# Stage B of a two-layer graph network: earlier loads of edge names, and a third chunk whose shared rows are carried

### What does this kernel compute?

```python
h = relu(layernorm(x));  agg = segment_sum(h[src], dst) / max(degree, 1)
x = x + agg @ W_l.T + h @ W_r.T
h = relu(layernorm(x));  agg = segment_sum(edge_attr, src)       # one row for each edge, summed by its source node
h = bn(silu(concat([h, agg]) @ W1 + b1)); h = bn(silu(h @ W2 + b2))   # bn over all nodes
x = x + h @ W3 + b3
```

### What was edited?

The first two chunks of a round were already served by carried rows from the last chunk of the round before; now the third is too, so `carried_3` has three matrices for each parity instead of two, the comparison covers 384 elements instead of 256, and `edge_product` has a fourth carrying matmul in each round. The third chunk's scatter no longer waits for the last scatter of the round before; the fourth does. The names of round r + 4 are loaded once the first scatter of round r has landed, no longer after the last one has. To make room, `w2s`, `b3b` and the statistics share one tile with `carried_3`, and the bias row b3b is loaded at the start of stage C instead of at the start of the kernel.

```diff
-        w2 = sb("w2", [P, D]); w3 = sb("w3", [P, D]); w2s = sb("w2s", [P, D])
-        b3b = sb("b3b", [P, D])
+        w2 = sb("w2", [P, D]); w3 = sb("w3", [P, D])
+        stats_place = sb("stats_place", [P, 12 * (RF + 1) + 2 * D])
+        w2s = stats_place[:, 12 * (RF + 1):12 * (RF + 1) + D]
+        b3b = stats_place[:, 12 * (RF + 1) + D:]
...
-        bst = sb("bst", [P, 2 * (RF + 1), 6])
+        bst = stats_place[:, 0:12 * (RF + 1)].rearrange("p (a s) -> p a s", s=6)
...
-        carried_3 = [bst[:, :, :].rearrange("p a s -> p (a s)")[:, k * 2 * P:(k + 1) * 2 * P]
-                     .rearrange("p (c q) -> p c q", q=P) for k in range(2)]
+        late_carry = 12 * (RF + 1) + 2 * D - 3 * P
+        assert late_carry >= 3 * P
+        carried_3 = [stats_place[:, at:at + 3 * P].rearrange("p (c q) -> p c q", q=P) for at in (0, late_carry)]
...
-            def load_b_edges(i, par, tail, spill, held=False):
+            def load_b_names(i, par):
+
+                if i:
+                    sp.wait_ge(*spread(par, i - 1))
+                sp.dma_start(halves[par], src_halves[2 * i + par]).then_inc(B["row_loaded"][par], 16)
+
+            def load_b_edges(i, par, tail, spill):
 
                 r = 2 * i + par
                 p = EDGE_TAIL if tail else P
-                if type(i) is not int or i:
-                    sp.wait_ge(*spread(par, i - 1))
-                if held:
-                    sp.wait_ge(*two_ago(s_end2, par, i - 1, 16))
-                sp.dma_start(halves[par], src_halves[r]).then_inc(B["row_loaded"][par], 16)
                 sp.wait_ge(*two_ago(B["summed"], par, i))
...
@@ def step_b
                         load_b_y(n, *third)
+                    if n == 0 and 2 * (i + 2) + par <= RF:
+                        load_b_names(i + 2, par)
...
-                if type(i) is not int or 2 * (i + 2) + par <= RF:
-                    load_b_edges(i + 2, par, type(i) is int and i + 2 == IT, 0, held=True)
+                if 2 * (i + 2) + par <= RF:
+                    load_b_edges(i + 2, par, i + 2 == IT, 0)
...
@@ stage C, after its first loads
+            sp.dma_start(b3b[:, :], b3.partition_broadcast(P)).then_inc(s_w, 16)
...
@@ def scatter_b
-                    if k > 1 and j == 2:
+                    if k > 1 and j == 3:
                         pool.wait_ge(*last(s_end2, par, i, 16))
...
@@ def compare_carry
-                    carried_3[par][:, :, 0:p], psN[par][:, 0:2, 0:p], names[:, 0, ROWS - 1:ROWS],
-                    alone[:, before, 1:2].unsqueeze(2).broadcast_to([P, 2, p]), ALU.is_equal, ALU.mult,
+                    carried_3[par][:, :, 0:p], psN[par][:, 0:3, 0:p], names[:, 0, ROWS - 1:ROWS],
+                    alone[:, before, 1:2].unsqueeze(2).broadcast_to([P, 3, p]), ALU.is_equal, ALU.mult,
...
@@ def edge_product
-                    taken_over = [] if carry is None or j > 1 else [(carried_3[par][:, j, :], ROWS - 1)]
+                    taken_over = [] if carry is None or j > 2 else [(carried_3[par][:, j, :], ROWS - 1)]
```

More of the change, by code:

```diff
@@ L696, in _ @@
                 sp.wait_ge(*this(s_sc1, par, IT - 2, 64))
+                load_b_names(0, par)
                 load_b_edges(0, par, False, 0)
@@ L700, in _ @@
             for par in range(2):
+                load_b_names(1, par)
                 load_b_edges(1, par, False, 0)
@@ L998, in add_bias_g @@
                     .then_inc(A["normed"][par], 1)
+            pool.wait_ge(s_w, 16 * 13)
             for i in range(3):
@@ L1014, in _ @@
                 act.dma_start(vecs[:, k:k + 1], column(v)).then_inc(s_w, 16)
-            act.dma_start(b3b[:, :], b3.partition_broadcast(P)).then_inc(s_w, 16)
             act.wait_ge(s_set, 1)
@@ L1146, in body_b @@
                     copy_v_b(*ahead[:3], ahead[4])
-            act.wait_ge(s_w, 16 * 13)
+            act.wait_ge(s_w, 16 * 12)
             for par in range(2):
@@ L1632, in _ @@
             count_edges(IT, 0, True)
-            pe.wait_ge(s_w, 16 * 13)
+            pe.wait_ge(s_w, 16 * 12)
             def transposes(t, ps_t, tail):
```

### What did one profiled run look like?

The page is one execution under the profiler, slowest core; times in us unless marked ns, Lnnn a source line. Parts: engine busy times, 40 slices in busy tenths (PEclk is TensorE's granted clock), DMA queues, the critical chain, the costliest instruction groups (busy, mean ns, idle before and its releaser), DMA issues.

```text
span 1411.5 us, 22965 instructions
## 1 busy us (share of the span) xinstructions
PE 1033.7 (73%) x5520; PEld 746.0 (53%) x5520; DVE 1067.8 (76%) x4687; ACT 858.0 (61%) x1688; POOL 882.1 (62%) x625
## 2 busy tenths in 40 slices
PE   0026767766676666666798899889878888999875
PEld 0025545555554544554565656556546675447765
DVE  2119888888877666765999999989955878787755
ACT  1017767777675565552788788878874546669610
POOL 7757887888888888876777787777770000002443
PEclk9978998999999998898899999999989999999999
DMA  9956888887776666666999999999978995216999
GB/s 353 394 218 158 220 208 211 214 182 153 173 167 133 137 154 148 135 145 155 223 236 245 236 256 244 248 229 244 234 182 278 363 316 175 89 60 245 406 407 366
DMA packets 195454, 315.41 MB, mean 223 GB/s; under 512 B 22704, under 2 KB 74326, under 8 KB 192288
## 3 DMA queue, kind: packets, MB, share of 16 engines
q1 hardware_dynamic: 127576, 266.55, 55.1%
q0 software_dynamic: 62720, 38.57, 22.6%
q10 hardware_dynamic: 5064, 9.29, 1.9%
HBM read 163.49 MB, written 150.84 MB: 223 GB/s over the span
## 4 chain that ended last, share of the span: by engine, by line
DMA 27%; POOL 26%; issue 25%; PE 12%; DVE 3%; SPq 3%; another core or an unknown queue 1%; ACT 1%; POOLq 0%; DVEq 0%; ACTq 0%
POOL acc L939 15%; DMA acc<-zT,target_b 8%; POOL acc L960 7%; DMA acc<-tabs,target_b 7%; DMA zT<-x_dram 7%; PE ps L1784 6%; POOL xin L917 4%; DMA xin<-acc 2%; PE ps L1748 1%; PE ps L1751 1%; PE ps L1645 1%; PE ps L1754 1%; DMA acc<-zT,tabs 1%; DMA res<-acc 1%
## 5 line engine op out<-in xcount | busy, mean ns | idle before, releaser
L1645 PE MATMUL ps<-zT 128*128 128x512 f32 (+5 forms) x784 | 263.4, 484 | 164.3 <-issue 87.6
L939 POOL DMA_INDIRECT acc<-zT,tabs x196 | 316.8, 1616 | 84.0 <-issue 62.9
L1645 PEld LDWEIGHTS ps<-zT 128*128 128x128 f32 (+1 forms) x784 | 159.8, 210 | 290.3 <-issue 179.8
L1397 DVE BATCH_NORM_STATS2 zT<-zT 128x6 f32<-128x128 f32 (+1 forms) x384 | 79.6, 279 | 149.1 <-DMA zT<-in_x_dram 101.6
L960 POOL DMA_INDIRECT acc<-zT,target_b x100 | 156.1, 1561 | 44.6 <-issue 23.7
L960 POOL DMA_INDIRECT acc<-tabs,target_b x96 | 150.8, 1571 | 45.6 <-issue 20.3
L917 POOL DMA_INDIRECT xin<-in_x_dram,tabs x140 | 143.5, 1025 | 42.6 <-issue 41.5
L1039 ACT ACTIVATE hT<-ps 128x1024 f32<-128x1024 f32 (+1 forms) x100 | 100.1, 1003 | 66.4 <-PE ps L1637 29.9
L1523 DVE BATCH_NORM_STATS2 bst<-zT (+1 forms) x168 | 107.2, 682 | 18.5 <-ACT zT L1183 17.3
L1637 PE MATMUL ps<-ident,zT 128*128 128x128 f32 (+1 forms) x784 | 111.5, 288 | 7.6 <-ACT zT L1031 7.2
L1306 DVE SCALAR_TENSOR_TENSOR zT<-ps,src_tab,zT 128x128 f32<-128x128 f32 (+1 forms) x196 | 95.3, 543 | 26.7 <-PE ps L1690 22.8
(11 more groups left out here) (202 smaller groups left out, 2277.8 us busy)
## 6 DMA issues: line engine op xcount, KB each, us to landing
acc<-zT SPq DMA_DIRECT2D x12, 2112.0 KB
acc<-bst SPq DMA_DIRECT2D x48, 528.0 KB
zT<-acc SPq DMA_DIRECT2D x97, 256.0 KB
zT<-in_x_dram SPq DMA_DIRECT2D x48, 512.0 KB
zT<-x_dram SPq DMA_DIRECT2D x42, 512.0 KB, 10.0
out_dram<-zT SPq DMA_DIRECT2D x42, 512.0 KB, 10.6
zT<-row_dram SPq DMA_DIRECT2D x49, 256.0 KB
x_dram<-xin SPq DMA_DIRECT2D x49, 256.0 KB
```

The lines of the kernel that those rows point to most:

```text
L939: pool.indirect_dma_start(acc1, bass.IndirectOffsetOnAxis(ap=target_a[:, k, j:j + 1], axis=0), v[:, j, :], None, compute_op=ALU.add).then_ ...
L1645: ins = nc.tensor.matmul(psA[:, 0:j + 1, 0:p], t[0:p, j, :], same[0:p, par, at:at + j + 1, 0:p], start=(j == ROWS - 1), stop=(j == 0))
```

### How long did it take before?

| | before |
|---|---|
| time, median of 3 | 1404.14 us (1395.74 to 1410.16) |
| profiled execution | 1413.22 us, span 1411.5 us |
| VectorE busy, whole span | 1067.8 us (76%) |
| TensorE busy, whole span | 1033.7 us (73%) |
| GpSimd busy, whole span | 882.1 us (62%) |
| GpSimd scatters of stage B, L960 | 156.1 + 150.8 us, 1561 and 1571 ns each |
| chain that ended last | DMA 27%, POOL 26%, issue 25%, PE 12% |

### Did it help?

Change in run time: -0.41%.

The changed kernel took 1393.97 us (median of 20 runs, 1387.08 to 1402.95) against 1400.72 us before (20 runs, 1394.46 to 1410.16): the medians differ by 6.75 us. The ratio is 0.9959, 95% interval 0.9941 to 0.9976, that is 3.4 to 8.3 us less. The profiled execution after took 1390.34 us with a span of 1388.5 us.

The account below looks back on a forecast made before the run. VectorE's floor in stage B, 7.52 us a round rising to 7.65 against 7.89, was taken to allow at most 11 us; some 0.15 us a round, 7 us off 1404.14, gave 1397 us, range 1386 to 1410.

Parts of the forecast that it names:

- two loosened waits: Stage B: TensorE waits 28.5 us for names, VectorE behind it 17.4; GpSimd waits 27.5 + 16.7 us for earlier scatters.
- Only part of the landing waits end at the third scatter: Stage B, GpSimd: of some 27 us of waits beyond its usual gap, only part end at the third chunk.
- The strongest counter-case: Stage B: full DMA engines set the landings, waits reappear at another semaphore, 0.13 us a round stays, 6 us; kernel 1410 us.
- 0.13 us a round: VectorE, stage B: the carried comparison grows from 256 to 384 elements, 0.48 to 0.61 us, over 47 rounds 6 us.
- the cap on the gain: Stage B: rounds of 7.89 us against VectorE's floor of 7.65 allow at most 0.24 us x 47 rounds = 11 us.
- The 0.15 us a round: Stage B: the expected gain in each round, 7 us in all, below the most that can be won.
- its move to cost nothing visible: Bias load: moving it was claimed to cost nothing visible; no size was given.

### Why was the prediction right in its sum, and where its steps missed?

**The main cause.** The gain came from GpSimd's scatters in stage B: the third scatter of each round no longer waits until the last one of the round before has landed. Two kernels that differ in this wait alone took 1392.50 and 1400.98 us. The stretches of stage B split accordingly: in the four traces with the wait (the kernel before, the bias load moved alone, the names early alone, and all the added work with both old waits), the first to the last scatter took 395.4 to 399.9 us; in the four without it, 389.5 to 393.7 us. The means are 397.6 and 391.6 us, a difference of 6.0 us, beside 6.75 us in the measured times.

**Which wait pays.** The prediction counted two loosened waits, GpSimd's and TensorE's wait for names (28.5 us, and VectorE behind it 17.4 us). This step failed for the names. With the earlier load alone TensorE's wait for names fell to 1.1 us, but its wait for the edge rows, which are loaded after the last landing of a round as before, rose from 3.1 to 27.3 us; VectorE's wait stayed at 16.5 us, and the time was 0.9978 of before with an interval that holds 1. With the third scatter freed and the names still late, VectorE's wait fell to 6.6 us and the time to 0.9915. Both loads hang on the landings of the scatters, so loading one of them earlier moved the wait to the other. That the interval of the earlier names alone reaches 0.9952 leaves room for a small share of theirs.

**Only part of the landing waits end at the third scatter.** This held. GpSimd's idle time beyond its gap of 0.30 us, worked out from the starts and durations of the scatters of 40 rounds (the fifth to the forty-fourth), was 12.6 us ahead of the third scatter in the profile before and 0.2 us after. But the first two scatters of a round, which still wait for landings, went from 5.0 + 3.5 us to 11.1 + 7.6 us. So 10 of 12.4 us came back one or two scatters later in this pair of profiles. The profile before is, however, the extreme of its kind: in the other three with the wait, the idle time ahead of the third scatter was 6.3 to 7.1 us. Over the four traces with the wait and the four without it, it fell from 8.2 to 0.2 us on average while that ahead of the first two rose from 14.3 to 16.4 us, so about a quarter came back. At all scatters it was 22.7 and 16.8 us: 5.9 us less, again the size of the measured gain. The strongest counter-case, that waits reappear at another semaphore and the kernel takes 1410 us, took place in this quarter; it didn't take the whole gain.

The Trainium skill's page "DMA: Bandwidth & Descriptors", under "Two DMAs through the same engine are not ordered", says that the completion semaphore is the order a kernel has and that the issuing engine should wait on it before a dependent transfer. What such a wait costs, the trace shows: in the kernel after a scatter takes 3.2 to 7.7 us from issue to landing, median 5.2. The third scatter waited for the one three places ahead of it, which at the bare spacing of 1.55 + 0.30 us starts 5.6 us earlier, about one landing; the fourth, which has the wait now, is four places behind, 7.4 us, and its idle time stayed at 0.2 us. No run here leaves out such a wait where rows are shared. Carrying the shared rows takes the third scatter's dependence away instead of waiting for it.

**The price on VectorE.** The sum charged 0.13 us a round, 6 us in all, and took VectorE's new floor of 7.65 us a round as the cap on the gain. The size was right (612 instead of 480 ns for the wider comparison). As long as the scatters wait, the charge is not seen: with all the added work and both old waits the kernel took 0.9985 of before, 1.1 us slower at the upper end of the interval, and VectorE has waits into which this work goes. Over forty rounds (from its fourth to its forty-fourth comparison over 512 elements) it idled 11.9 to 18.4 us in the four traces with the wait, least in the one with the added work. The cap held: in these forty rounds a round on VectorE took 7.92 us before and 7.71 after, and its idle time fell from 16.2 to 4.1 us. So behind the change VectorE is close to setting the pace itself. One more small comparison, on top of the kernel with the third scatter freed and the names late, added 6.1 us of work over forty rounds; 1.5 us of it lengthened them, and the time was 1393.28 us against 1392.50. What still more work there would cost, no run shows.

The Trainium skill's page "Perfetto Trace Analysis", under "Identifying the Most-Contended Engine", names the engine with the highest occupancy and says to optimise it first. By that rule VectorE would be first here, 98 us of 100 in one window before against 77 for GpSimd; the measurement decides otherwise, as 8.5 us came from one wait on GpSimd with no work taken off VectorE, and VectorE's idle time went with it. GpSimd's records leave out a gap of 0.30 us ahead of each scatter; four scatters with it take 4 x (1.55 + 0.30) = 7.4 us, and by the starts of the scatters 14 of the 48 full rounds after took 7.4 to 7.5 us.

**The size.** 7 us were forecast and 6.75 measured. The 0.15 us a round behind the 7 us were chosen between nothing and the cap of 0.24 us, not added up from the waits. That they came out so close is in part luck, and no evidence for the names, which were counted in and added nothing that shows.

**The bias load.** The prediction took its move to cost nothing visible. This held: alone it gave 1.0006, interval 0.9985 to 1.0028.

### What carries over to other kernels?

- When several waits shrink together, the trace can't say which one paid. Put one back alone: here a single line, the wait of the third scatter, was worth 8.5 us, while a names wait of 28.5 us, taken away alone, came back as a wait of 27.3 us for the next load.
- An engine whose busy share is below the others can still set the pace when each of its instructions has a fixed gap and waits for transfers of its own. Add the gap before comparing floors, count what comes back at the next wait that is still there, and look at how little idle time the fuller engine has left afterwards (here 4.1 us in forty rounds).
- Compare two profiles stage by stage; two single spans may differ by more than the kernels do, here by 23.0 us against 6.75. One pair is not enough for a share either: in this one most of the wait seemed to come back, over four and four traces a quarter.

### What was not expected of the hardware?

In the profile before, twelve of VectorE's instructions between 83 and 98 us ran 0.29 to 0.30 us each, eleven of them with 1.1 us or more of idle time ahead, and no wait in the trace that explains it. In the profiles after, of the names alone and of the bias load alone the same instructions follow each other without such gaps. The start of stage A was 11 to 12 us later in that one profile. No run tested the cause.
